# Transformer block on one core: weighted sums two quads at a time, with three places for side work in a round of two periods

## The diff under test

Two periods become one round with three places for side work. In a round v TensorE does scores 2v+1, the first place, weighted sums 2v-2 and 2v-1 in a row, the second place, scores 2v+2, and the third place; ScalarE's loop and VectorE's follow the same order. The ring of exponentials has 16 blocks for 14 (its room comes from two arrays of the routing laid into `down_turn`). The list of side work is made anew in nominal microseconds: of the 180 tasks 61 come to stand at the first place, 84 at the second and 35 at the third (before: 95 and 85 at the two places), and it ends in round 129, where before it ended in period 258. VectorE's two routing chains go two steps forward a place for one.

```diff
-RING = 14
+RING = 16
...
-HOLDS = {"turn": 2, "gate": 2, "shared": 3, "y": 3, "rank": 2, "keys": 3, "query": 3, "norm": 2, "range": 2,
-         "up": 3, "down": 2, "mix": 1, "out": 1}
+ROUND = 4.2
+PLACES = (0.4, 2.6, 3.1)
+HOLDS = {"turn": 1.7, "gate": 2.4, "shared": 2.5, "y": 3.2, "rank": 1.5, "keys": 2.4, "query": 2.6, "norm": 1.8, "range": 1.5,
+         "up": 2.5, "down": 1.5, "mix": 0.9, "out": 1.1}
...
-RATE = 0.35
-LATE = 2.8
+RATE = 0.37
...
+    k, free, done, started, ranked, routed_end = 9, 0.0, 0.0, 9, False, 0.0
+    while first or shared or routed or last or fixed or not merged:
+        v, place = divmod(k, 3)
+        now = v * ROUND + PLACES[place]
...
         if task:
-            at[t] = task
+            at[k] = task
             done += WORK[task[0]]
-            t += HOLDS[task[0]]
-        else:
-            t += 1
+            free = now + HOLDS[task[0]] - (0.5 if task[0] == "shared" and place == 1 else 0)
+        k += 1
...
+        from_last, expert_base = (down_turn[:, 0, k * UNIT:(k + 1) * UNIT].rearrange("p (j e) -> p j e", e=ROUTED) for k in range(2))
...
-            for u in range(PERIODS + 1):
-                for h in range(2):
-                    if u < MAIN:
-                        exponentials(2 * u + h)
-                    gate(SIDE_AT.get(2 * (u - 1) + h))
-                if u == 19:
+            exponentials(0)
+            exponentials(1)
+            for v in range(ROUNDS):
+                for k in range(3):
+                    if 4 * v + 2 + k < 2 * MAIN:
+                        exponentials(4 * v + 2 + k)
+                    gate(SIDE_AT.get(3 * v + k))
+                if 4 * v + 5 < 2 * MAIN:
+                    exponentials(4 * v + 5)
+                if v == EXP_AT:
...
-            for u in range(PERIODS):
-                for h in range(2):
-                    t = 2 * u + h
+            for v in range(ROUNDS):
+                for k in range(3):
+                    t = 3 * v + k
                     if t in SIDE_AT:
                         side_work(SIDE_AT[t])
-                    if h == 0 and u and u % GROUPS_A_STEP == 0:
-                        take_output(u // GROUPS_A_STEP - 1)
+                    if k == 0 and v and 2 * v % GROUPS_A_STEP == 0 and 2 * v <= MAIN:
+                        take_output(2 * v // GROUPS_A_STEP - 1)
                     next(before, None)
-                    if t > GATED_AT:
-                        next(routes, None)
-                    if t > RANKED_AT:
-                        next(slots, None)
+                    for _ in range(2):
+                        if t > GATED_AT:
+                            next(routes, None)
+                        if t > RANKED_AT:
+                            next(slots, None)
...
-            for u in range(PERIODS):
-                if u + 1 < MAIN:
-                    scores(u + 1)
-                if 2 * u in SIDE_AT:
-                    side_matmuls(SIDE_AT[2 * u])
-                if 0 < u <= MAIN:
-                    weigh(u - 1)
-                if 2 * u + 1 in SIDE_AT:
-                    side_matmuls(SIDE_AT[2 * u + 1])
+            for v in range(ROUNDS):
+                if 2 * v + 1 < MAIN:
+                    scores(2 * v + 1)
+                if 3 * v in SIDE_AT:
+                    side_matmuls(SIDE_AT[3 * v])
+                if 0 < 2 * v <= MAIN:
+                    weigh(2 * v - 2)
+                    weigh(2 * v - 1)
+                if 3 * v + 1 in SIDE_AT:
+                    side_matmuls(SIDE_AT[3 * v + 1])
+                if 2 * v + 2 < MAIN:
+                    scores(2 * v + 2)
+                if 3 * v + 2 in SIDE_AT:
+                    side_matmuls(SIDE_AT[3 * v + 2])
```

More of the change, by code:

```diff
@@ L52 @@
 assert CAPACITY % UNIT == 0 and SLOTS <= NO_SLOT
-ROUTED_FROM = 150
-HOLDS = {"turn": 2, "gate": 2, "shared": 3, "y": 3, "rank": 2, "keys": 3, "query": 3, "norm": 2, "range": 2,
-         "up": 3, "down": 2, "mix": 1, "out": 1}
+ROUND = 4.2
+PLACES = (0.4, 2.6, 3.1)
+HOLDS = {"turn": 1.7, "gate": 2.4, "shared": 2.5, "y": 3.2, "rank": 1.5, "keys": 2.4, "query": 2.6, "norm": 1.8, "range": 1.5,
+         "up": 2.5, "down": 1.5, "mix": 0.9, "out": 1.1}
 WORK = {"turn": 0.7, "gate": 1.5, "shared": 0.85, "y": 2.2, "rank": 0.5, "keys": 1.0, "query": 1.0, "norm": 0.6, "range": 0.4,
         "up": 1.0, "down": 1.0, "mix": 0.4, "out": 0.6}
-RATE = 0.35
-LATE = 2.8
+RATE = 0.37
+ROUNDS_A_BATCH = CHUNKS_A_BATCH // CHUNKS_A_GROUP // 2
+SHARED_UNTIL = 125 * ROUND
+RANKED_FROM, ROUTED_FROM = 11.3 * ROUND, 34 * ROUND
 def place_side_work():
@@ L70, in place_side_work @@
     for b in range(1, BATCHES):
[L71 to L74, removed]
+        early = 15 if b == 1 else 22
+        fixed += [((ROUNDS_A_BATCH * b - early + n) * ROUND, t) for n, t in enumerate((("keys", b, 0), ("keys", b, 1), ("query", b, 0), ("query", b, 1)))]
+    fixed += [(25 * ROUND, ("norm", 0)), (43 * ROUND, ("norm", 1)), ((ROUNDS_A_BATCH * 2 - 5) * ROUND, ("norm", 2)),
+              ((ROUNDS_A_BATCH * 3 - 5) * ROUND, ("norm", 3)), ((ROUNDS_A_BATCH * 3 - 2) * ROUND, ("range",))]
     fixed = sorted(fixed)
@@ L85, in place_side_work @@
         routed += [("up", n), ("down", n)]
[L86 to L89, removed]
+    last, merged = [], False
+    k, free, done, started, ranked, routed_end = 9, 0.0, 0.0, 9, False, 0.0
+    while first or shared or routed or last or fixed or not merged:
+        v, place = divmod(k, 3)
+        now = v * ROUND + PLACES[place]
+        before_turn = place == 0 and 2 * v % GROUPS_A_STEP == 0
@@ L90, in place_side_work @@
         task = None
-        if first:
+        if now < free:
+            pass
+        elif first:
             task = first.pop(0)
-            from_t, done = t, 0.0
-        elif not ranked and t >= RANKED_FROM:
+            started = now
+            done = 0.0
+        elif not ranked and now >= RANKED_FROM:
             task, ranked = ("rank",), True
-        elif fixed and t >= fixed[0][0]:
+        elif fixed and now >= fixed[0][0]:
             task = fixed.pop(0)[1]
[L98 to L102, removed]
-                else:
[L104 to L116, removed]
@@ new lines, in place_side_work @@
+        elif done <= RATE * (now - started):
+            if routed and now >= ROUTED_FROM:
+                if not (before_turn and routed[0][0] == "up"):
+                    task = routed.pop(0)
+                    routed_end = now
+            else:
+                if not routed and not merged:
+                    merged = True
+                    for pair in range(PAIRS):
+                        last += [("mix", *divmod(pair, 4)), ("out", *divmod(pair, 4))]
+                        n = -(-len(shared) // max(1, 3 * PAIRS // 4 - pair))
+                        last += shared[:n]
+                        shared = shared[n:]
+                if last:
+                    pair = last[0][1] * 4 + last[0][2] if last[0][0] == "mix" else 0
+                    ready = ((pair + 1) * HALVES * GROUPS_A_STEP // 2 + 1) * ROUND
+                    gathered = routed_end + 4 + 5.3 * (pair + 1)
+                    if last[0][0] != "mix" and not (before_turn and last[0][0] == "shared") or now >= ready and now >= min(gathered, (MAIN // 2 - 5) * ROUND):
+                        task = last.pop(0)
+                if not task and shared and not (before_turn and shared[0][0] == "shared"):
+                    task = shared.pop(0)
@@ L117, in place_side_work @@
         if task:
-            at[t] = task
+            at[k] = task
             done += WORK[task[0]]
-            t += HOLDS[task[0]]
-        else:
-            t += 1
+            free = now + HOLDS[task[0]] - (0.5 if task[0] == "shared" and place == 1 else 0)
+        k += 1
     return at
-RANKED_FROM = 46
 SIDE_AT = place_side_work()
-SLOTS_AT = max(SIDE_AT) + 1
-PERIODS = max(MAIN + 1, SLOTS_AT // 2 + 1)
+ROUNDS = max(MAIN // 2 + 1, max(SIDE_AT) // 3 + 1)
+EXP_AT = max(SIDE_AT[t] == ("gate", BATCHES - 1) and t // 3 for t in SIDE_AT) + 1
@@ L164, in program @@
         group_of_bf = sb("group_of_bf", [P, 32], bf16)
-        from_last = sb("from_last", [P, ALL_TILES, ROUTED])
-        expert_base = sb("expert_base", [P, ALL_TILES, ROUTED])
         zeros = sb("zeros", [P, EMBED])
```

## The computation

```python
x  = [4, 1024, 128]
xn = layernorm(x)
# attention: 16 heads of 8, one key and value head shared by all
q  = (xn @ Wq.T + bq) * 8**-0.5
k, v = split(xn @ Wkv.T + bkv)                 # 8 columns each
probs = softmax(q.reshape(4, 16 * 1024, 8) @ k^T)   # each batch: 16384 rows x 1024 keys
attn = (probs @ v) regrouped to 128 columns @ Wo.T + bo
# mixture of experts: 8 routed, top 2, capacity 1280 each; 2 shared
scores = softmax(xn @ gate_w.T); top 2, weights normalised, kept if within capacity
y  = sum over the chosen experts of w * ((silu(xn @ we_gate.T) * (xn @ we_up.T)) @ we_down.T)
sh = (silu(xn @ ws_gate.T) * (xn @ ws_up.T)) @ ws_down.T
out = x + attn + y + sh
```

## Where the time went without the edit

| | |
|---|---|
| time, median of 3 | 610.2 us (610.17 to 613.5) |
| profiled execution | 611.23 us, its span 609.5 us |
| TensorE matmul (PE) busy | 557.0 us, 91% |
| TensorE weight load (PEld) busy | 212.8 us, 35% |
| ScalarE (ACT) busy | 516.2 us, 85% |
| VectorE (DVE) busy | 257.3 us, 42% |
| GpSimd (POOL) busy | 154.7 us, 25% |
| granted TensorE clock, mean | 0.978 |

### Profiler output for the unedited kernel

One profiled execution on the slowest core, in us unless ns is written; L12 is line 12 of the kernel. 1 busy time (PEld: TensorE's weight loads), 2 busy tenths in 40 slices (PEclk: granted clock), 3 DMA queues, 4 the chain that ended last, 5 costly groups with the idle time before them and its releaser, 6 DMA issues. The chain is left out here.

```text
span 609.5 us, 10624 instructions
## 1 busy us (share of the span) xinstructions
PE 557.0 (91%) x3988; PEld 212.8 (35%) x3988; DVE 257.3 (42%) x641; ACT 516.2 (85%) x592; POOL 154.7 (25%) x174
## 2 busy tenths in 40 slices
PE   3599897999999999989999999999999999899992
PEld 2234232443444332333333333333343334233331
DVE  4973579333332435433223333632423332244443
ACT  2487776898888998989989998899999998899980
POOL 2200232777773000200000000200000000777773
PEclk9799998999999999999999999999999999999996
DMA  5398220942113000532020212332000000222332
GB/s 143 78 258 240 65 59 19 173 66 55 52 50 101 1 27 2 141 97 74 19 75 26 71 31 60 80 98 70 18 9 19 10 18 15 57 79 79 79 78 55
DMA packets 66774, 41.85 MB, mean 69 GB/s; under 512 B 15648, under 2 KB 62496, under 8 KB 66720
## 3 DMA queue, kind: packets, MB, share of 16 engines
q1 hardware_dynamic: 61808, 32.52, 20.9%
q0 software_dynamic: 4096, 8.40, 5.2%
q10 hardware_dynamic: 816, 0.21, 0.2%
HBM read 15.88 MB, written 16.84 MB: 54 GB/s over the span
## 5 line engine op out<-in xcount | busy, mean ns | idle before, releaser
L500 ACT ACTIVATE probs<-ps 128x1024 f32<-128x1024 f32 x512 | 491.2, 1032 | 51.5 <-PE ps L940 44.0
L955 PE MATMUL ps<-probs,v_sb 128*32 128x512 f32 x2048 | 276.1, 611 | 3.8 <-DVE o_turned L673 3.8
L940 PE MATMUL ps<-queries,keys 32*128 32x512 f32 x1024 | 131.6, 503 | 17.9 <-DVE keys L572 4.0
L940 PEld LDWEIGHTS ps<-queries,keys 32*128 32x128 f32 x1024 | 49.7, 184 | 194.3 <-ACT probs L500 166.9
L468 POOL DMA_INDIRECT xs<-results_dram,info x64 | 61.6, 962 | 148.1 <-issue 148.1
L685 DVE SCALAR_TENSOR_TENSOR gated<-tanh_sb,ps 128x256 f32<-128x256 f32 x72 | 30.3, 421 | 151.0 <-ACT tanh_sb L509 150.1
L455 POOL DMA_INDIRECT slots_dram<-xs,slot_idx x64 | 62.8, 981 | 30.5 <-issue 19.2
L955 PEld LDWEIGHTS ps<-probs,v_sb 128*32 128x32 f32 x2048 | 40.8, 108 | 68.6 <-issue 44.5
L441 POOL TENSOR_TENSOR q_sq<-q_rows 128x1024 bf16<-128x1024 f32 x4 | 8.1, 2027 | 207.7 <-DVE q_rows L730 193.1
L761 DVE COPY down_turn<-ps 128x512 f32<-128x512 f32 x39 | 27.0, 691 | 58.1 <-PE ps L1003 52.6
L990 PE MATMUL ps<-down_turn,routed_w 128*128 128x256 f32 x160 | 45.2, 405 | 1.5 <-DVE down_turn L761 1.5
(11 more groups left out here) (138 smaller groups left out, 321.5 us busy)
## 6 DMA issues: line engine op xcount, KB each, us to landing
slots_dram<-zeros SPq DMA_DIRECT2D x1, 5120.0 KB, 18.9
xs<-slots_dram SPq DMA_DIRECT2D x8, 640.0 KB, 5.0
results_dram<-down_turn SPq DMA_DIRECT2D x40, 128.0 KB, 1.8
queries<-q_high SPq DMA_DIRECT2D x30, 128.0 KB, 2.6
queries<-q_low SPq DMA_DIRECT2D x30, 128.0 KB, 2.7
base<-x SPq DMA_DIRECT2D x64, 32.0 KB, 1.9
out<-out_sb SPq DMA_DIRECT2D x32, 64.0 KB
xs<-x SPq DMA_DIRECT2D x3, 512.0 KB, 5.4
```

The costliest lines, as they stand in the source:

```text
L500: nc.scalar.activation(probs[:, to:to + 2, :], ps[:, s:s + 2, :], ACT.Exp, bias=-SHIFT).then_inc(exp_done, 1)
L940: last = nc.tensor.matmul(ps[:, (4 * u + g) % SCORE_BANKS, :], keys[rows, b % 2, c * P:(c + 1) * P], queries[rows, pair % 8, half * BANK:( ...
L955: last = nc.tensor.matmul(ps[32 * g:32 * g + 32, O_BANK, :], v_sb[:, b * TILES + c, :], probs[:, (4 * q + g) % RING, :], start=c == 0, sto ...
```

## Expected

The prediction took a chain between TensorE and ScalarE through six score banks to bound the main loop. 128 rounds of 3.96 us (507 us), side tasks 120 us, 24 us ahead and some 13 behind gave 664 us, range 636 to 682.

## On the chip

Change in run time: +13.9%.

The kernel after the change takes 695.2 us (median of 4, 694.38 to 696.41) against 610.24 us: ratio 1.139, 95% interval [1.137, 1.142]. Its profiled execution has a span of 692.6 us.

The account below looks back on a forecast made before the run.

Parts of the forecast that it names:

- The chain: Main loop: ScalarE starves after three exponentials; a round is 1.63 + 0.43 + 1.9 = 3.96 us plus side work in two places.
- The ring of 16 blocks: Ring of exponentials in the main loop: claimed to hold back nothing, having room; no time added.
- The third place hides its work: Half round of scores, exponential, scores (1.63 us): side work in its third place hides, up to 1.2 us.
- The pair saves little: Weighted sums on TensorE: two quads in a row take 1.9 us, a little saved by the missing switch.
- side work, 141 tasks at 0.85 us, 120 us in all: First two places of the rounds: about 141 side tasks add their full TensorE time, 0.85 us each, 120 us.
- the routing chain: VectorE's routing steps beside the main loop: claimed to hold back nothing, having room; no time added.
- The ends: Outside the main loop: 24 us ahead of it and some 13 behind the last weighted sums.
- The forecast's other case: Main loop: cheaper pairs and hidden ScalarE work give rounds of about 4.2 us, 582 us whole; faster by over 1%: 0.10.

## Looking back

### Why the prediction had the direction and the mechanism, and too small a size

The time rose by 85.0 us, from 610.24 to 695.2 us. The forecast was 664 us, a rise of 54 us, with a range of 636 to 682 us that ended below what was measured.

**Main cause.** Taking the weighted sums two quads in a row puts 1.85 us of TensorE time, with two places of side work around it, between one quad of scores and the next, while the score banks hold no more than three exponentials of 0.94 us ahead. ScalarE runs dry in this long half of the round, and TensorE then waits for it in the short half (scores, exponential, scores): its wait for exponentials went from 4.0 to 116.3 us. With everything else of the change in place and the second quad put back behind the next scores (and the output bank taken by VectorE a place later, as the bank then fills later) the kernel took 620.1 us: the pairing is worth 75.1 us of the 85.0. The old kernel with pairs alone took 651.6 us against 609.8, 41.8 us more; its old list has 92 of the 180 tasks in the long half, the new one 145. So pairing and placement of the side work cost together: with the pairs kept and no task behind them in the long half, 59.0 us came back.

**The chain: right.** The forecast said that ScalarE starves after three exponentials, and that the round is the 1.63 us of scores, exponential, scores, plus 0.43 us up to the weighted sums, plus 1.9 us for two quads, plus the side work in the first two places. The trace after has 1.64, 0.43 and 1.85 us, 3.92 us for an empty round against 3.96. The ring of 16 blocks held nothing back, as forecast: ScalarE shows no wait for weighted sums. Two engines lengthen the loop by waiting for each other: ScalarE's exponentials wait 111.8 us for scores (44.0 before), and scores wait 116.3 us for exponentials (4.0 before), with no more work on either.

**The third place hides its work: right.** With the pairs kept and the 84 tasks of the second place moved to the third, the kernel took 636.2 us for 695.2, expected at 620 to 640 us. In the trace after the change the short halves of rounds 1 to 126, with 35 tasks in them, are only 0.3 us longer in all than the 1.64 us of an empty one.

**The pair saves little: right.** Two quads in a row take 1.85 us where two apart take 2.00. The Trainium skill's page "FP8 and Floating Point Precision", section "TensorE Precision Notes", says that a true fp32 product takes four passes through the array, and its page "TensorE: Matmul & The Clock Gate", section "Wait — 56ns, not 53.3ns?", gives 215.7 ns from start to start for 512 columns at 2.4 GHz. The estimate from the two pages is 0.86 us for a quad whose four products run side by side, 1.73 us for a pair; this trace comes near it, with 1.85 us.

**The term that failed: side work, 141 tasks at 0.85 us, 120 us in all.** In the trace after, the main loop goes from the first scores at 22.7 us to the end of the last weighted sums at 681.9 us, 659 us, or 5.15 us a round. 128 empty rounds of 3.92 us are 502 us, and over 150 us are left. From scores to scores, the long halves of rounds 1 to 126 exceed an empty one (2.28 us) by 153 us, where the forecast had 120. Three parts of the difference can be named:

- The price of a task was read off one down task (0.86 us) and used for all. A routed up task takes 1.06 us, and a task of shared outputs (sixteen matmul records of 128 columns) 1.98 us (578.97 to 580.95). Priced by kind from such rows, an estimate, the 141 tasks sum to about 137 us, 17 us more than forecast.
- TensorE waits 6.4 us for VectorE at the shared up tasks, 2.6 us before the change; the longest wait is 3.48 us, where it was 2.62. The forecast said that the routing chain, now two steps a place, holds nothing back. Most of the longest wait is older than the change. In both kernels VectorE itself first stands for ScalarE's routing exponential (3.43 us after, 3.35 before) and then does routing steps ahead of the gate that TensorE needs: seven of them after the change, five before. The two added steps take about 0.9 us, as much as this wait grew. A second wait, of 2.04 us, ended at 94.02 us. No run took the doubled steps back, so this is read from the traces and not shown by an experiment.
- The granted clock was 0.79 between 60 and 100 us, where before it was 0.96, and 0.78 for 0.88 between 24 and 60 us. The pair that starts at 58.72 us took 3.64 us, where a pair otherwise has 1.92. Three such pairs cost about 5 us, and the gate tasks ahead of two of them 2 us more. The forecast had no term for the clock.

These rows show the wait before the change (L613 the first routing step behind the exponential, L685 the gate, L983 the shared up task):

```profile
68.89 0.42 DVE L613 TENSOR_REDUCE route_col<-route 128x32 f32<-128x256 f32 x1 [3.35 <-ACT route L518]
...
71.11 0.42 DVE L685 SCALAR_TENSOR_TENSOR gated<-tanh_sb,ps 128x256 f32<-128x256 f32 x1
...
72.21 0.70 PE L983 MATMUL ps<-xn_t,wg 128*128 128x256 f32 x2 [2.62 <-DVE hid L690]
```

and these, from the kernel after, a slow pair and the wait (L968 the pair, L625 the first routing step, L697 the gate, L996 the shared up task):

```profile
58.72 3.64 PE L968 MATMUL ps<-probs,v_sb 128*32 128x512 f32 x16
...
83.08 1.92 PE L968 MATMUL ps<-probs,v_sb 128*32 128x512 f32 x16
84.25 0.42 DVE L625 TENSOR_REDUCE route_col<-route 128x32 f32<-128x256 f32 x1 [3.43 <-ACT route L530]
...
87.38 0.42 DVE L697 SCALAR_TENSOR_TENSOR gated<-tanh_sb,ps 128x256 f32<-128x256 f32 x1
...
88.48 0.70 PE L996 MATMUL ps<-xn_t,wg 128*128 128x256 f32 x2 [3.48 <-DVE hid L702]
```

The clock is in these windows of 40 us, 60 to 100 us, first before and then after the change (busy us of PE, PEld, DVE, ACT and POOL, then the granted clock, DMA share and GB/s):

```profile
60.00:100.00 40.00, 33.66 (x222) 11.37 (x222) 28.57 (x65) 30.08 (x35) 9.48 (x4) 0.96 0.18 49
```

```profile
60.00:100.00 40.00, 29.68 (x182) 12.16 (x174) 17.49 (x40) 21.81 (x27) 9.46 (x4) 0.79 0.18 49
```

**The ends: nearly right.** The first exponential starts at 23.5 us (24 forecast), and 10.7 us stand behind the loop (13 forecast).

**A sum that does not come out.** The forecast's other case, rounds of 4.2 us, was given as 582 us; with the same ends, 24 and 13 us, 128 such rounds are 575 us. The forecast itself does not rest on it.

**Not settled.** Without the pairs, and with the output bank taken later, the kernel is still 10.4 us slower than before. In that run TensorE waits 8.2 us for VectorE at the shared up tasks (2.6 before), and the granted clock is 0.87 between 60 and 100 us (0.96 before). Which part of the new list brings them, and whether they are the whole of it, was not tried.

### What to carry to other kernels

When two engines hand work to and fro through a few buffers, count how much work the consumer has in hand when the producer turns to something else, and compare it with all that stands in between in program order; work on one side of a hand-over can be free and on the other cost its full length, as here a task moved from the second place to the third was worth 0.70 us. Joining two like pieces of work saves the switch (0.15 us a pair here, 1.85 for 2.00) and doubles the time for which the other engine is left alone. Price each kind of task from its own row, from start to start, before multiplying by a hundred; and when a run undoes one part, look for what was placed to match it on the other engines: here the second quad alone put back gave 645.0 us, and with VectorE's output step moved to match 620.1.

### What the runs showed of the hardware

- A routed up task (four matmul records of 256 columns, fp32) takes 1.06 us from its start to the next group's, at the first place and at the second alike, and a down task with its two transposes 0.86 to 0.87 us, though one is listed with 1.13 us busy and the other with 0.71 and 0.38. Start to start is what the round is made of.
- TensorE ran at the lower of its two clocks, 1.2 GHz, in stretches of the first 100 us: three pairs took 3.41 to 3.64 us for 1.92. Behind the wait of 3.48 us that ended at 88.48 us the granted clock was 0.83 up to 91.1 us and 0.50 from there to 95.0. It was 1.00 over the stretch from 100 to 300 us, although TensorE then still waited more than a microsecond in many rounds for exponentials. The Trainium skill's "TensorE: Matmul & The Clock Gate", section "Why this matters for your kernels", warns that idle gaps in TensorE's work can take it back to the lower clock; this trace agrees in that one place.
- The three slow pairs (45.49, 58.72 and 72.16 us) had no such gap ahead of them: each came right behind a gate task, sixteen matmul records of only 16 columns. The gate task is not enough by itself: in the kernel before, each of the three took 1.96 us and the quad behind it 1.06 us, with a granted clock of 1.00. With pairs alone in the old kernel, two pairs right behind gate tasks took 1.92 us. Why the clock fell was not tried.
